# Attention scores and row maxima on opposite halves of TensorE's rows

**Profile.** The page is one execution under the profiler, slowest core; times in us unless marked ns, Lnnn a source line. Parts: engine busy times, 40 slices in busy tenths (PEclk is TensorE's granted clock), DMA queues, the critical chain, the costliest instruction groups (busy, mean ns, idle before and its releaser), DMA issues. The chain is left out here.

```text
span 1734.7 us, 64404 instructions
## 1 busy us (share of the span) xinstructions
PE 1597.8 (92%) x26621; PEld 1187.8 (68%) x26621; DVE 1255.2 (72%) x3502; ACT 1107.7 (64%) x2059; POOL 538.4 (31%) x1114
## 2 busy tenths in 40 slices
PE   2889999999999999999999999999999998995993
PEld 1436777777777777777777777777767776655992
DVE  5996658787878787878787878787777235532996
ACT  3336676767676767676766676667666665334881
POOL 5422121233132313231323132314101011772567
PEclk9999999999999999999999999999999999997996
DMA  2377684665464446544654465446433672424452
GB/s 56 128 193 210 147 189 104 166 172 134 106 149 99 120 90 146 105 129 80 149 100 127 85 142 102 133 81 148 84 72 73 127 202 44 128 83 115 138 168 63
DMA packets 490854, 211.89 MB, mean 122 GB/s; under 512 B 332391, under 2 KB 464164, under 8 KB 490560
## 3 DMA queue, kind: packets, MB, share of 16 engines
q1 hardware_dynamic: 475968, 165.77, 42.8%
q0 software_dynamic: 14592, 42.00, 6.9%
HBM read 105.73 MB, written 102.85 MB: 120 GB/s over the span
## 5 line engine op out<-in xcount | busy, mean ns | idle before, releaser
L934 ACT ACTIVATE w<-sc,escale 128x512 f32<-128x512 f32 x1024 | 688.3, 687 | 396.9 <-PE sc L731 249.1
L1135 DVE TENSOR_REDUCE mx<-mix 128x1 f32<-128x512 f32 x960 | 646.7, 685 | 238.9 <-PE mix L711 229.1
L710 PE MATMUL mix<-WE 128*128 128x512 f16 x960 | 394.7, 411 | 22.0 <-DVE mx L1135 14.5
L724 PE MATMUL sc<-QC,KC 104*128 104x128 f16 x4096 | 400.7, 221 | 4.6 <-ACT w L934 2.7
L750 PE MATMUL pv<-w,VC 128*9 128x128 f32 x8192 | 380.6, 274 | 4.5 <-DVE rel_s L1149 2.5
L724 PEld LDWEIGHTS sc<-QC,KC 104*128 104x128 f16 x4096 | 271.0, 98 | 161.1 <-issue 78.5
L711 PE MATMUL mix<-Wn,WE 128*128 128x256 f16 (+1 forms) x960 | 289.5, 302 | 0.0
L750 PEld LDWEIGHTS pv<-w,VC 128*9 128x9 f32 x8192 | 174.3, 90 | 146.9 <-issue 129.3
L925 ACT ACTIVATE WE<-qp,hmask 128x256 f16<-128x256 f16 x512 | 249.2, 501 | 24.5 <-PE sc L711 20.5
L757 PE MATMUL rel<-w,Rv 128*32 128x128 f32 x5120 | 259.6, 273 | 0.8 <-issue 0.8
L731 PE MATMUL sc<-QT,Wt 96*128 96x64 f16 x5120 | 259.1, 193 | 0.0
(11 more groups left out here) (224 smaller groups left out, 1843.6 us busy)
## 6 DMA issues: line engine op xcount, KB each, us to landing
qm_d<-ks POOLq DMA_DIRECT2D x48, 512.0 KB, 4.2
QT<-qm_d SPq DMA_DIRECT2D x32, 768.0 KB
kt_d<-ks SPq DMA_DIRECT2D x48, 256.0 KB
KC<-kt_d SPq DMA_DIRECT2D x128, 96.0 KB
xs_d<-zrow SPq DMA_DIRECT2D x5, 2056.0 KB, 12.6
vs_d<-vst SPq DMA_DIRECT2D x16, 576.0 KB, 5.5
VC<-vs_d SPq DMA_DIRECT2D x32, 288.0 KB
orl_d<-rel_s SPq DMA_DIRECT2D x512, 8.0 KB
```

The source lines that it names most:

```text
L710: nc.tensor.matmul(nat[:], lq, kn[b2][:, KEYS_AT[t]:KEYS_AT[t] + S], start=True, stop=False, skip_group_check=True)
L724: mm = nc.tensor.matmul(bank[:, P * g:P * g + P], KC[j][:, b2, g, 0 if near else 1, :], qc[:, g, :, 32 * q8:32 * q8 + 32], start=(g == 0), ...
L934: nc.scalar.activation(w[tile % 2][:, slot % 4, slot // 4 % 2].rearrange("p h q -> p (h q)"), sc[slot % 2][:], ACT.Exp, scale=escale[:, 0: ...
L1135: nc.vector.tensor_reduce(mx[:, k:k + 1], nat[:], AX.X, ALU.max).then_inc(s["mx_done"], 1)
```

**Starting point.**

| | before |
|---|---|
| median of 3 | 1738.62 us |
| profiled execution, its own time | 1736.38 us |
| its span | 1734.7 us |
| TensorE matmuls busy | 1597.8 us, 92% |
| VectorE | 1255.2 us, 72% |
| ScalarE | 1107.7 us, 64% |
| GpSimd | 538.4 us, 31% |
| mean granted TensorE clock | 0.98 |

**Reference program.**

```python
B, S, D, H, hd, M = 16, 512, 128, 16, 8, 128          # x is (16, 512, 128)
idx = clip(r[None, :] - r[:, None], -M, M) + M
content  = einsum('bhqd,bhkd->bhqk', q, k)
relative = einsum('bhqd,qkd->bhqk', q, rel_k[idx])
w   = softmax((content + relative) / sqrt(hd))
out = einsum('bhqk,bhkd->bhqd', w, v) + einsum('bhqk,qkd->bhqd', w, rel_v[idx])
x   = x + layernorm(out @ Wo.T + bo)                   # q, k, v from layernorm(x)
x   = x + layernorm(ffn(layernorm(x)))                 # 16 experts, top 1, and a shared one
```

**Patch.** The rows of the array are divided in two halves of 64. The scores of batch element b2 use half b2 (two heads per content matmul, 52 rows, 64 columns, eight per slot; the relative part in two matmuls per group of four queries, 64 rows each, instead of one of 96). The row-maximum matmuls of the same slot use the other half: each takes eight heads (64 rows) and all 512 keys, and the relative part is split in two matmuls ("sides"). Slots now alternate between the two batch elements, the order of the matmuls of a slot is interleaved, and preparation and finishing pieces come after every second slot. Loads, masks and tables follow the new layout: twice as many, smaller loads of Q for both jobs, four stores of the maxima instead of two, two stores of the shifted queries instead of three, and eight masked copies of 8-head masks by ScalarE instead of sixteen.

```diff
-    KC = [sb(f"KC{j}", [ROWS_CON, 2, 4, 2, P], F16) for j in range(NT)]
-    QC = [sb(f"QC{r}", [ROWS_CON, 2, 4, 4, P], F16) for r in range(2)]
-    QT = [sb(f"QT{r}", [ROWS_REL, 2, H, P], F16) for r in range(2)]
+    KC = [sb(f"KC{j}", [P, H8, 2, P], F16) for j in range(NT)]
+    QC = [sb(f"QC{r}", [P, H8, 2, P], F16) for r in range(2)]
+    QT = [sb(f"QT{r}", [P, 2, H, P], F16) for r in range(2)]
...
-        def natural(n, b2, k, nat):
+        def natural_content(n, b2, k, nat):
...
+            heads = slice(HB * r, HB * r + HB)
+            nc.tensor.matmul(nat[:], Qb[half][heads, t % 2, :, m], kn[b2][heads, KEYS_AT[t]:KEYS_AT[t] + S], start=True, stop=False, skip_group_check=True)
+
+        def natural_relative(n, b2, k, side, nat):
...
+            mm = nc.tensor.matmul(nat[:, near], le, Wn[heads, x0:x0 + P * (last - first)], start=False, stop=(side == 1), skip_group_check=True)
+            if side == 1:
+                mm.then_inc(s["nat_ps"], 1)
...
+            rows = slice(HB * b2, HB * b2 + ROWS_CON)
+            for g in pairs:
+                mm = nc.tensor.matmul(sc[slot % 2][:, 64 * g:64 * g + 64], KC[j][rows, g, 0 if near else 1, :], QC[t % 2][rows, g, :, 32 * q8:32 * q8 + 32],
                                       start=(g == 0), stop=not near, skip_group_check=True)
...
+            for b in quads:
+                x0 = WT_0 + P * (j - t) - NU * (NB * q8 + b)
+                for m in range(2):
+                    mm = nc.tensor.matmul(view[:, :, b, :], Wt[rows, x0:x0 + P], qt[:, m, :, NB * q8 + b, :],
+                                          start=False, stop=(b == NB - 1 and m == 1), skip_group_check=True)
...
         def turn(i, prev, nxt, nxt2):
             for slot in range(SLOTS):
-                scores(i, slot)
+                near = abs(slot // 32 - slot // 8 % 4) <= 1
+                b2, k, nat = slot // 64, slot % 64, bank("row max", slot)
+                content(i, slot, range(1))
                 if nxt:
                     wait_for_bank(pe, ("row max", slot), i, prev, nxt, nxt2)
-                    natural(i + 1, slot // 64, slot % 64, bank("row max", slot))
...
+                    natural_content(i + 1, b2, k, nat)
+                content(i, slot, range(1, H8))
+                if nxt:
+                    natural_relative(i + 1, b2, k, 0, nat)
+                if near:
+                    relative(slot, range(3))
+                if nxt:
+                    natural_relative(i + 1, b2, k, 1, nat)
+                if near:
+                    relative(slot, range(3, NB))
+                if slot % 2 == 0:
+                    continue
...
```

More of the change, by code:

```diff
@@ L57 @@
 ROWS_HEAD = ROWS_TERM + 2
-ROWS_REL = NU * ROWS_TERM
-ROWS_CON = 4 * ROWS_HEAD
+ROWS_CON = 2 * ROWS_HEAD
+HB = P // 2
+U8 = NU * HD
 NE8 = 8
+H8 = H // 2
 SLOTS = 2 * NT * NT * NS
@@ L178, in attention_phase @@
     we16 = we32.bitcast(F16)
[L179 to L183, removed]
+    n16 = NE8 * H8 * 32
+    Qb = [we16[:, n16 * r:n16 * (r + 1)].rearrange("p (t n m) -> p t n m", t=2, m=8) for r in range(2)]
+    Qn = we16[:, 2 * n16:7 * n16].rearrange("p (n k) -> p n k", k=32)
+    kn = [we16[:, 7 * n16 + 2 * S * r:7 * n16 + 2 * S * (r + 1)] for r in range(2)]
+    at = (7 * n16 + 4 * S) // 2
     xt = [we32[:, at + S * r:at + S * (r + 1)].rearrange("p (t d) -> p t d", t=NT) for r in range(2)]
@@ L195, in attention_phase @@
     qs = sb("qs", [P, 2, S], F16)
-    qp = [sb(f"qp{r}", [P, NE8, NT, 16], F16) for r in range(2)]
+    qp = [sb(f"qp{r}", [P, NE8, 2 * NT, 8], F16) for r in range(2)]
     ks = sb("ks", [P, 2, NT, 2, P], F16)
@@ L280, in attention_phase @@
     for slot in range(SLOTS):
-        shared.append(("row max", slot))
+        if slot % 2 == 0:
+            shared += [("row max", slot), ("row max", slot + 1)]
         for half in range(2):
@@ L386, in _ @@
         for e in range(NE8):
-            c = OFF0 - WN_0 - 16 * e
-            sp.dma_start(Wn[HD * e:HD * e + HD, 0:WN_W], rpart[0][:, c:c + WN_W]).then_inc(s["sp_set"], 16)
+            c = OFF0 - WN_0 - 8 * e
+            for r in range(2):
+                row = HB * r + HD * e
+                sp.dma_start(Wn[row:row + HD, 0:WN_W], rpart[0][:, c:c + WN_W]).then_inc(s["sp_set"], 16)
         with nc.allow_non_contiguous_dma(reason="small table, once"):
@@ L398, in load_wt @@
             for u in range(NU):
[L399 to L402, removed]
+                c = OFF0 - WT_0 - u
+                for b2 in range(2):
+                    for kp in range(2):
+                        row = HB * b2 + U8 * kp
+                        sp.dma_start(Wt[row + u:row + U8:NU, 0:WT_W], rpart[kp][:, c:c + WT_W]).then_inc(s["wt_ld"], 16)
         def load_rv():
@@ L435, in load_qn @@
             sp.sem_inc(s["sp_passed"], 1)
[L436 to L439, removed]
+            src = qn_d[bass.ds(c * P, P)].rearrange("(r h d) (e k) -> r e d h k", r=2, d=HD, e=NE8)
+            for r in range(2):
+                for e in range(NE8):
+                    row, col = HB * r + HD * e, NE8 * H8 * (2 * half + 1) + H8 * e
+                    sp.dma_start(Qn[row:row + HD, col:col + H8, :], src[r, e, :, :, 32 * half:32 * half + 32]).then_inc(qn_ld[half], 16)
         def store_kv(n, b2):
@@ L455, in store_max @@
             sp.sem_inc(s["sp_passed"], 1)
-            at_least(sp, "ms_st", 32 * group)
-            dst = qt_d[bass.ds((2 * n + b2) * H, H)].rearrange("h r (t e b) -> r t e h b", t=NT, e=NE8)
+            at_least(sp, "ms_st", MS_STORES * group)
+            dst = qt_d[bass.ds((2 * n + b2) * H, H)].rearrange("(g h) r (t e m) -> r t g e h m", g=2, t=NT, m=8)
             for part in range(2):
-                sp.dma_start(dst[ROWS_TERM + part, t], ms[:, part, 16 * t:16 * t + 16]).then_inc(s["ms_st"], 16)
+                for r in range(2):
+                    sp.dma_start(dst[ROWS_TERM + part, t, r], ms[:, part, 16 * t + 8 * r:16 * t + 8 * r + 8]).then_inc(s["ms_st"], 16)
         def load_q(n, t):
@@ L470, in load_q @@
                 sp.sem_inc(s["sp_passed"], 1)
-            sp.wait_ge(s["ms_st"], 32 * (NT * (2 * n + 1) + t + 1))
+            sp.wait_ge(s["ms_st"], MS_STORES * (NT * (2 * n + 1) + t + 1))
             sp.sem_inc(s["sp_passed"], 1)
[L473 to L480, removed]
+            for b2 in range(2):
+                src = qt_d[bass.ds((2 * n + b2) * H, H)].rearrange("(g hh) r q -> hh r g q", hh=2)
+                for hh in range(2):
+                    row = HB * b2 + ROWS_HEAD * hh
+                    sp.dma_start(QC[r][row:row + ROWS_HEAD, :, hh, :], src[hh, :, :, P * t:P * t + P]).then_inc(qc_ld[r], 16)
+            for b2 in range(2):
+                near = qm_d[bass.ds((2 * n + b2) * H, H), :, :, :, P * t:P * t + P].rearrange("h d u m q -> m (d u) h q")
+                for qpart, kpart in ((0, 0), (0, 1), (1, 0)):
+                    row = HB * b2 + U8 * kpart
+                    sp.dma_start(QT[r][row:row + U8, qpart], near[qpart]).then_inc(qc_ld[r], 16)
         def load_kv(n, j):
@@ L491, in load_kv @@
             sp.sem_inc(s["sp_passed"], 1)
[L492 to L495, removed]
+            for b2 in range(2):
+                src = kt_d[bass.ds((2 * n + b2) * H, H)].rearrange("(g hh) r t v k -> hh r g t (v k)", hh=2)
+                for hh in range(2):
+                    row = HB * b2 + ROWS_HEAD * hh
+                    sp.dma_start(KC[j][row:row + ROWS_TERM].rearrange("r g v k -> r g (v k)"), src[hh, :, :, j, :]).then_inc(kc_ld[j], 16)
             sp.dma_start(VC[j][:].rearrange("p b v h n -> p b (v h n)"),
@@ L694, in _ @@
         pe.wait_ge(s["dve_set"], DVE_SET_DONE)
-        def natural(n, b2, k, nat):
+        def natural_content(n, b2, k, nat):
             c = 2 * n + b2
+            pair, r = k // 2, 1 - k % 2
+            t, m = pair // 8, pair % 8
+            half = t // 2
             if k == 0:
@@ L701, in natural @@
             if k % 32 == 0:
[L702 to L706, removed]
+                pe.wait_ge(qn_ld[half], QN_LOADS * (c + 1))
+                pe.wait_ge(s["qb_done"], 2 * c + half + 1)
+            heads = slice(HB * r, HB * r + HB)
@@ L707, in natural @@
+            nc.tensor.matmul(nat[:], Qb[half][heads, t % 2, :, m], kn[b2][heads, KEYS_AT[t]:KEYS_AT[t] + S], start=True, stop=False, skip_group_check=True)
+        def natural_relative(n, b2, k, side, nat):
+            pair, r = k // 2, 1 - k % 2
+            t, m = pair // 8, pair % 8
             first, last = NEAR_BLOCKS[t]
             near = slice(NEAR_OUT[t], NEAR_OUT[t] + P * (last - first))
-            x0 = WN_0 - P * t - b + P * first
-            nc.tensor.matmul(nat[:], lq, kn[b2][:, KEYS_AT[t]:KEYS_AT[t] + S], start=True, stop=False, skip_group_check=True)
@@ new lines, in natural_relative, with content @@
+            col = NE8 * H8 * (2 * (t // 2) + 1 - side)
+            x0 = WN_0 - P * t - 64 * side - m + P * first
+            le = Qn[heads, col:col + P, 16 * (t % 2) + 8 * side + m]
```

(106 more changed lines are left out.)

33 lines of the change are left out of this document (15 added, 18 removed).

**After the run.** The kernel now needs 3.5% more time.

The changed kernel takes 1796.7 us (median of 10 runs, 1786.3 to 1807.1) against 1735.2 us (10 runs of before on the same chip), a ratio of 1.0351 with a 95% interval of 1.0317 to 1.0385. The forecast was 1700 us.

What follows compares the result with a forecast made beforehand. TensorE was taken to bound the long middle, 197 of 200 us busy. Seven turns save 80 us, the last adds 21, net 59 less; 20 given back makes 1700 us, range 1655 to 1760.

Steps and rivals of the forecast that it cites:

- The halves of the array overlap: In slots with both jobs, the row-maximum half, about 0.5 us, should run beside the score half, 0.72 us.
- halves that do not overlap: Near slots become the sum of both halves, 1.19 us, making about 1960 us; slower outcomes as a whole got 0.21.
- What a slot takes when nothing waits: In seven turns with both jobs, near slots save 0.07 us and far slots 0.12: 80 us less.
- The last turn, scores alone, gets longer by 21 us: In the last turn, 80 near slots go from 0.46 to 0.72 us each, adding 21 us.
- Waits for VectorE and small misfits of the two halves give back 20 us: As slots shorten, VectorE holds TensorE back more often and out-of-step pieces of the halves cost something: 20 us together.

**Why the prediction was wrong.**

It forecast 1700 us; 1796.7 were measured, on the other side of no change.

- **The halves of the array overlap: right.** Scores and row maxima start 0.01 us apart and run side by side. The Trainium skill, "TensorE: Matmul & The Clock Gate", Part 3, has several small matmuls run concurrently in the same array, each with a tile position of its own, and the trace agrees. So the one way to a slower kernel that was priced, halves that do not overlap (1960 us), fell; the kernel got slower in another way. (That price also left out the far slots, which would have been 0.06 to 0.16 us longer each.)
- **What a slot takes when nothing waits: right in direction, too cautious.** A pair of near slots, those with a relative part, takes 2.41 us instead of 2.74 when nothing waits, which is 0.17 a slot where 0.07 was forecast; a pair of far slots, without it, 1.98 instead of 2.22, as forecast. Over a turn's 64 pairs that is 152.4 to 133.7 us, 19 us, where 11 were forecast.
- **The last turn, scores alone, gets longer by 21 us: 11 us measured**, mostly since the scores of two neighbouring slots are on opposite halves too and overlap at their border (a clean near pair there went from 2.01 to 2.41 us, by 0.40 and not by 0.52).
- **Waits for VectorE and small misfits of the two halves give back 20 us: this is the term that failed.** The times of slots that wait for nothing promised 7 x 19 less in seven turns and about 14 more in the last, 117 us less; the turns took 46 us more. So waits, and what a lower clock added, took about 163 us. VectorE was named, but only as a rate, and two other suppliers, the fetch of TensorE's instructions and SyncE's queue of loads and stores, were not looked at.
- **Main cause: TensorE outran what feeds it, its own instructions above all.** The changed kernel gives TensorE's queue 74,185 recorded instructions instead of 53,705, in slots that are shorter. Idle time at which its queue stood for nothing rose from 2.8 to 42.8 us in the eight turns; 49 of the 52 such waits over 0.2 us lie at the same place of every 256 instructions and end 1.0 to 1.8 us behind a 16 KB packet of code. With the same columns in 5,120 fewer matmuls (the two relative matmuls of a group made as one of 128 columns, which puts a part of the scores in the wrong columns) that idle time was 8.5 us, 34 less, and the kernel took 1756.0 us, 41 less. Near pairs got 0.12 us shorter in it too, so the 41 us are not fetch alone.
- **The row maxima** on VectorE are worth 28 us: with half the columns reduced, 0.42 us instead of 0.68, the changed kernel took 1769.0 us. Some 11 us of this lie ahead of the turns, in the first pair's row maxima, which the kernel before makes too; about 23 lie in turns 3 to 7. With both changes, fewer matmuls and half the columns reduced, it took 1722.0, faster than the kernel before (ratio 0.9922), but it does less work, and the kernel before was not run with the shorter reduction. So this is no like-for-like gain, and what the overlap would be worth if it were fed is not shown.
- **The start and the first two turns: the forecast put nothing there.** They lost 19 and 23 us. The kernel before with nothing changed but its loads and stores, split about as finely as in the changed one (288 issues in the fourth turn instead of 220; 290 there), took 1762.4 us, 25 more than before, 8.6 of it ahead of the first exponential and 10.1 in the first two turns. In the changed kernel SyncE issues for 142 us of a 177 us turn instead of 106 of 172, so the loads that VectorE needs for finishing come late; it stood 14.9 us for one of them in the first turn, with row maxima behind it in its order.
- **A rival that fell:** that the wait for the row-maximum bank stands too early in a slot. With a near slot's content scores ahead of it the kernel took 1803.9 us, no less.

Taken together, 41, 28 and 25 us make 94. That this is close to the 97 us between forecast and measurement is chance. Slots that wait for nothing promised 58 us more than was forecast (117 and not 59), so what has to be explained is larger: waits took 143 us beyond the 20 that were given back, and the start 19, 162 in all. Some 68 us of these have no run behind them. The three figures also come from different kernels and were not removed all at once, and a part of the 28 is no cost of the change. What they show is that each of the three suppliers holds TensorE back, the fetch of its instructions the most.

How much of it is the clock was not separated. In the turns TensorE was granted its lower level, 1.2 GHz, for 64 us instead of 10. The longest stretch of it, 17 us, begins at 278.9 us, inside the 14.4 us wait (TensorE idle from 276.6 to 290.9), and lasts 5 us beyond its end. TensorE was busy for 50 us at that level, and for 10 before; eight weighted-value matmuls took 0.39 us there (starts at 292.14 and 292.53) and 0.22 at full clock, so the 40 us more cost about 17, an estimate from these rows. The kernels that took 41 and 75 us less were granted the lower level for 75 and 82 us, so it does not tell them apart from the changed kernel.

Of the 19 us that the start lost, 10.7 are there before the first row-maximum matmul, which waits 13.9 us for its loads and starts at 53.7 us instead of 43.0; with the finer loads and stores alone it started at 49.2. Why the rest was lost is open; the granted clock was 0.66 to 0.76 between 80 and 140 us, where before it was 0.91 to 1.00.

**What to carry to other kernels.**

When a change makes TensorE's work denser by packing the array, count the instructions and not only the columns: a matmul of 64 columns and its weight load take as many instructions as one of 512, and 256 recorded instructions in 3.6 us (172 in a clean pair of 2.41) was more than was delivered here. Count the loads that the new layout asks for as well, on the queue that issues them, and ask what stands behind each late one in the order of its consumer. The unblocked time of a stage is a floor; put beside it how close every supplier is to its own.

**What the runs showed of the hardware.**

- A matmul of 32 columns with its weight load takes 25 ns from start to start (16 in 0.40 us), one of 64 columns 30 ns, one of 128 columns 57 ns: two of 32 columns take 50 ns where one of 64 takes 30. The Trainium skill, "TensorE: Matmul & The Clock Gate", under "Back-to-back issue gap", has a floor of about 25 ns for up to 64 columns; the trace agrees at 32 and is 5 ns above it at 64.
- TensorE's code arrives in packets of 16,384 bytes on a queue of its own, one for every 256 recorded instructions: 210 of them before and 289 after. With a median of 1.1 us each, the longest after took 2.8 us (1.8 before). A wait for one showed as "issue" and lasted up to 2.7 us.
- Two matmuls on opposite halves of the rows, each with weight loads of its own, start within 0.01 us of each other, 512 columns beside seven times 64.
- Splitting small stores and loads finer costs issue time, not bytes: a store of half of a group's maxima took 0.78 us of SyncE on average and a whole one 1.03, so twice as many took 200 us in the kernel instead of 132, while the queue of these transfers moved 165.9 MB instead of 165.8.
